# The expert stage of an SSM, mixture-of-experts and attention kernel: convolution on GpSimd, routing weights by DMA

### Which function is being tuned?

```python
xn = layernorm(x)
# SSM branch, front part
proj = rmsnorm(xn, norm_w) @ W_in.T                  # 256 channels of x_branch, 256 of gate
xc = silu(depthwise_conv(x_branch, conv_w) + conv_b) # 4 taps along time, causal, per channel
dt = soft_clamp(softplus(xc @ W_dt.T + b_dt), 0.001, 0.1, 0.5)
Bp, Cp = xc @ W_B.T, xc @ W_C.T                      # the recurrence follows in the next stage
# mixture of experts: 16 experts 64 wide, top 4 of 2 of 4 groups, and 2 shared ones
h = silu(xn @ gate_w.T) * (xn @ up_w.T)
combine = scatter(tidx, 2.5 * normalised sigmoid scores)   # tokens x 16
g = silu(sum_e combine[:, e] * (h[e] @ down_w[e].T) + shared)
```

### Which lines change?

Each chunk's input projection is now formed once (two products) and kept in SBUF. GpSimd multiplies it by the four taps, shifted in time, and adds them up. The routing weights go to DRAM as 16 rows of 512 tokens and come back by four DMAs that repeat each row over 64 partitions; the spread products and the bf16 split are gone. VectorE weights expert pair j-1 right after it has multiplied pair j, and the down product of pair j is issued after the gate and up products of pair j+2. The widths and all that hangs on them are done for the chunk whose experts are running, the convolution for the next one.

The diff, cut to its core:

```diff
+                if has_routing(kk):
+                    wait(cT_ok, cT_ok.at(k1))
+                    sp.dma_start(scratch["cs"][bass.ds(k1 * E_ALL, E_ALL), :], cT[:]).then_inc(c_st.sem, 16)
...
-                    wait(xc_ok, xc_ok.at(k1))
+                    wait(c_st, c_st.at(k1))
+                    if has_rows(kk):
+                        wait(hid_ok, hid_ok.at(k, 0))
+                    for i in range(2):
+                        for h in range(2):
+                            sp.dma_start(cb[h * 64:(h + 1) * 64, 1 - p, i * 4:i * 4 + 4],
+                                         scratch["cs"][bass.ds(k1 * E_ALL + i * 8, 8), :].rearrange(
+                                             "(j h) t -> h j t", h=2)[h:h + 1].broadcast_to([64, 4, MT])).then_inc(
+                                                 cb_ld[i].sems[1 - p], 16)
...
+            def convolve(k, c, t, n):
+
+                shifted = xi[:, c, t * B:t * B + MT]
+                ready(tap_ok, tap_ok.at(k, n))
+                pool.tensor_scalar(tap[:] if t else acc[:, c], shifted, taps[:, c, t:t + 1], None,
+                                   ALU.mult).then_inc(tap_ok.sem, 1)
+                if t:
+                    pool.wait_ge(tap_ok.sem, tap_ok.at(k, n + 1))
+                    pool.tensor_tensor(acc[:, c], acc[:, c], tap[:], ALU.add).then_inc(tap_ok.sem, 1)
...
+            def body(k, p, kk):
...
+                for j in range(NJ - 1):
+                    if j == 1 and has_norms(kk):
+                        roots(k + 2)
+                    if not has_routing(kk):
+                        continue
+                    if j == 0:
+                        ready(xi_ok, xi_ok.at(k1))
+                        ready(xc_ok, xc_ok.at(k1, 0))
+                    for c, t, n in (((0, 0, 0), (0, 1, 1)), (), ((0, 2, 3),), ((0, 3, 5),), ((1, 0, 7), (1, 1, 8)),
+                                    ((1, 2, 10),), ((1, 3, 12),), ())[j]:
+                        convolve(k1, c, t, n)
...
-            def gate_up(k, p, j, s):
...
+            def gate_up(k, p, j):
+                s = (p + j) % 2
+                pe.wait_ge(hb_ok.sem, hb_ok.at(k, j - 1))
                 pe.matmul(gu[:, s, 0], gate_w[:, j * P:(j + 1) * P], xnT[:, p], start=True, stop=True)
                 pe.matmul(gu[:, s, 1], up_w[:, j * P:(j + 1) * P], xnT[:, p], start=True,
...
-            def spread(k, p, j):
-
-                if j == 0:
-                    pe.wait_ge(cT_ok.sem, cT_ok.at(k))
-                pe.wait_ge(hid_ok.sem, hid_ok.at(k, j if j else -1))
-                pe.matmul(pc[:], sel[:, j * P:(j + 1) * P], cT[:, p], start=True, stop=True).then_inc(cb_ok.sem, 1)
-
...
+            def project(k):
                 pe.wait_ge(xrT_ok.sem, xrT_ok.at(k))
                 for c in range(2):
-                    for t in range(4):
-                        mm = pe.matmul(gu[:, s, c], conv_w[:, t, c * P:(c + 1) * P],
-                                       xrT[:, p, t * B:t * B + MT], start=(t == 0), stop=(t == 3))
+                    mm = pe.matmul(pair[:, c], w_in[:, c * P:(c + 1) * P], xrT[:], start=True, stop=True)
                 mm.then_inc(cv_ps.sem, 1)
...
+            def body(k, p, kk):
+                k1, k2 = k + 1, k + 2
+                if kk == 0:
+                    pe.wait_ge(w_load, 16 * 3)
+                if has_experts(kk):
+                    gate_up(k, p, 0)
+                if has_rows(kk):
+                    down(k - 1, 1 - p, NJ - 2)
+                if has_experts(kk):
...
+                    widths(k, p, 0)
...
+                    logits_of(k1, 1 - p)
+                if has_experts(kk):
+                    gate_up(k, p, 1)
+                if has_rows(kk):
+                    down(k - 1, 1 - p, NJ - 1)
+                if has_experts(kk):
+                    widths(k, p, 1)
+                    gate_up(k, p, 2)
+                    down(k, p, 0)
+                    pe.wait_ge(fq_ok.sem, fq_ok.at(k, 2))
...
+                    gate_rows(k1)
...
+                    gate_up(k, p, 3)
+                    down(k, p, 1)
...
+                    turn_g(k - 1)
...
+                    gate_up(k, p, 4)
                     down(k, p, 2)
...
+                    gate_up(k, p, 5)
                     down(k, p, 3)
...
+                    turn_xc(k, p)
...
+                    turn_c(k1)
...
+                    gate_up(k, p, 6)
                     down(k, p, 4)
...
+                    turn_xr(k2)
...
+                    gate_up(k, p, 7)
                     down(k, p, 5)
...
+                    project(k2)
...
+                    gate_up(k, p, 8)
                     down(k, p, 6)
...
             def weighted(k, p, j):
-
                 s = (p + j) % 2
+                if j % 4 == 0:
+                    v.wait_ge(cb_ld[j // 4].sems[p], cb_ld[j // 4].at(k, p, 2))
+                v.wait_ge(down_ok.sem, down_ok.at(k, j - 1))
                 v.wait_ge(hb_ok.sem, hb_ok.at(k, j + 1))
-                if j < NJ - 1:
-                    v.wait_ge(cb_ok.sem, cb_ok.at(k, j + 1))
-                    v.wait_ge(down_ok.sem, down_ok.at(k, j - 1))
-                    v.tensor_tensor(hid[:, s], hb[:, s], pc[:], ALU.mult).then_inc(hid_ok.sem, 1)
-                else:
-                    v.sem_inc(hid_ok.sem, 1)
...
-
-                v.wait_ge(cT_ok.sem, cT_ok.at(k, 0))
-                yield link(v.tensor_copy(hi[:], r["c"][:]))
-                yield link(v.tensor_copy(c3[:, :, 0:16], hi[:]))
-                yield link(v.tensor_tensor(r["r1"][:], r["c"][:], c3[:, :, 0:16], ALU.subtract))
-                yield link(v.tensor_copy(hi[:], r["r1"][:]))
-                yield link(v.tensor_copy(c3[:, :, 32:48], hi[:]))
-                yield link(v.tensor_tensor(c3[:, :, 64:80], r["r1"][:], c3[:, :, 32:48], ALU.subtract))
-                v.sem_inc(c3_ok.sem, 1)
...
+
+                for j in range(NJ):
                     if has_experts(kk):
-                        multiplied(k, p, j, 1 - p if j == 6 else p)
...
+                        multiplied(k, p, j)
+                        if j:
+                            weighted(k, p, j - 1)
+                    if j == 0:
+                        if has_norms(kk):
+                            moments_of(k + 2, p)
+                        if kk == -2:
+                            inner_weights()
...
+                        if has_experts(kk):
...
+                            width_rows(k, 0)
+                    if j == 1:
+                        route(5)
+                        if has_experts(kk):
+                            width_rows(k, 1)
+                    if j == 2 or j == 3:
+                        route(10)
+                    if j == 4:
+                        route(DCH + 1)
+                        if has_experts(kk):
+                            softplus(k)
+                    if j == 5 and has_norms(kk):
```

More of the change, by code:

```diff
@@ L126, in expert_phase @@
         w_in = sb("w_in", [P, 2 * DI])
-        taps = sb("taps", [P, 4, DI])
-        conv_w = sb("conv_w", [P, 4, DI])
+        taps = sb("taps", [P, 2, 4])
         dtbc_w = sb("dtbc_w", [P, 2, DI + 2 * NS])
@@ L133, in expert_phase @@
         b_tanh = sb("b_tanh", [P, 1])
-        xc = sb("xc", [P, 2, MT])
+        xi = sb("xi", [P, 2, HALO + MT])
+        acc = sb("acc", [P, 2, MT])
+        tap = sb("tap", [P, MT])
+        xc = sb("xc", [P, 2, 2, MT])
         G = sb("G", [P, MQ, DI])
@@ L167, in expert_phase @@
         th_ok = cnt("th_ok", 1)
-        c3_ok = cnt("c3_ok", 1, 1)
+        c_ok = cnt("c_ok", 1)
         c_tp = cnt("c_tp", 1)
         cT_ok = cnt("cT_ok", 1, 1)
+        cb_ld = [Alternate(ctx, nc, f"m_cb_ld{i}", 2) for i in range(2)]
         gu_ok = cnt("gu_ok", NJ)
@@ L179, in expert_phase @@
         stats_ok = cnt("stats_ok", 1)
[L180 to L181 removed]
+        DCH = 35
         cv_ps = cnt("cv_ps", 1)
[L184 removed]
+        xi_ok = cnt("xi_ok", 1)
+        tap_ok = cnt("tap_ok", 15, 1)
+        xc_ok = cnt("xc_ok", 2, 1)
         gt_ps = cnt("gt_ps", 1)
@@ L229, in load @@
             def load(kn, slot):
-                sp.dma_start(x_in[:, slot], rows_of_x(kn)).then_inc(x_load.sems[slot], 16)
-            def rows_of_x(kn):
-                return io["x_tm"][bass.ds(kn * MT, MT), :].rearrange("(q p) d -> p q d", p=P)
+                sp.dma_start(x_in[:, slot], io["x_tm"][bass.ds(kn * MT, MT), :].rearrange(
+                    "(q p) d -> p q d", p=P)).then_inc(x_load.sems[slot], 16)
             load(0, 0)
[L236 to L240, removed]
+            for dst, src in ((ident[:], "ident"), (router_w[:], "router_w"), (e_bias[:], "e_bias")):
+                sp.dma_start(dst, io[src]).then_inc(front_load, 16)
+            for dst, src in ((w_in[:], "w_in"), (cols[:, 2:3], "norm_w"), (cols[:, 0:2], "conv_b"),
+                             (taps[:].rearrange("p c t -> p (c t)"), "taps")):
                 sp.dma_start(dst, io[src]).then_inc(inner_load, 16)
```

(175 more changed lines are left out.)

304 lines of the change are left out of this document (98 added, 206 removed).

### Where does the old version spend its time?

The page is one execution under the profiler, slowest core; times in us unless marked ns, Lnnn a source line. Parts: engine busy times, 40 slices in busy tenths (PEclk is TensorE's granted clock), DMA queues, the critical chain, the costliest instruction groups (busy, mean ns, idle before and its releaser), DMA issues. The chain is left out here.

```text
span 1952.5 us, 33078 instructions
## 1 busy us (share of the span) xinstructions
PE 1640.7 (84%) x10712; PEld 972.6 (50%) x10712; DVE 1428.3 (73%) x2937; ACT 1086.5 (56%) x1773; POOL 774.8 (40%) x500
## 2 busy tenths in 40 slices
PE   4799999999999998598988888888888757777766
PEld 2444445444444453355555555555555446656652
DVE  2666666666666665488888888888988747888767
ACT  2333333333333333577888888888887635555534
POOL 1000000100000000577878877887877543334300
PEclk9899999999999999678788888878888878989978
DMA  4233333222333221755555555555555242121002
GB/s 137 86 109 112 116 108 107 102 102 102 117 111 115 97 103 71 154 137 134 145 144 137 142 141 146 145 136 150 141 141 143 70 117 65 43 64 53 13 1 86
DMA packets 257299, 212.11 MB, mean 109 GB/s; under 512 B 21440, under 2 KB 243648, under 8 KB 257184
## 3 DMA queue, kind: packets, MB, share of 16 engines
q1 hardware_dynamic: 257184, 210.69, 36.8%
HBM read 126.72 MB, written 83.89 MB: 108 GB/s over the span
## 5 line engine op out<-in xcount | busy, mean ns | idle before, releaser
L942 POOL TENSOR_TENSOR s_z<-s_a,s_dtb 128x1024 f32<-128x1024 f32 x256 | 596.2, 2367 | 8.6 <-DMA s_dtb<-dt 8.6
L967 PE MATMUL s_U<-s_dtx,s_bd 32*128 32x256 f32 x2048 | 337.5, 453 | 99.0 <-DVE s_h L1133 69.9
L1118 DVE TENSOR_TENSOR s_a<-s_h,s_dA 128x512 f32<-128x512 f32 x512 | 326.9, 679 | 35.3 <-ACT s_dA L1057 35.1
L967 PEld LDWEIGHTS s_U<-s_dtx,s_bd 32*128 32x128 f32 x2048 | 201.2, 210 | 207.7 <-DVE s_h L1133 119.7
L1133 DVE TENSOR_TENSOR s_h<-s_a,s_U 128x512 f32<-128x512 f32 x460 | 293.3, 677 | 0.0
L1057 ACT ACTIVATE s_dA<-s_z 128x512 f32<-128x512 f32 x512 | 286.2, 592 | 12.0 <-DVE s_a L1118 6.2
L1049 ACT ACTIVATE s_z<-s_z 128x1024 f32<-128x1024 f32 x256 | 267.0, 1043 | 5.1 <-POOL s_z L942 5.1
L307 POOL TENSOR_SCALAR m_pt<-m_mv 128x4 f32<-128x4 f32 x16 | 3.7, 230 | 609.5 <-DVE m_mv L638 609.5
L513 ACT ACTIVATE m_sl<-m_gu 128x512 f32<-128x512 f32 x144 | 85.4, 593 | 207.3 <-PE m_gu L327 207.2
L326 PE MATMUL m_gu<-m_xnT,m_gate_w 128*128 128x512 f32 x288 | 159.1, 635 | 46.1 <-DVE m_hb L616 40.1
L1011 PE MATMUL s_Y<-s_h,s_cd 128*32 128x256 f32 x2048 | 188.9, 533 | 0.1
(11 more groups left out here) (188 smaller groups left out, 2502.3 us busy)
## 6 DMA issues: line engine op xcount, KB each, us to landing
bcd<-m_bcd SPq DMA_DIRECT2D x32, 1024.0 KB, 4.0
s_dtb<-dt SPq DMA_DIRECT2D x256, 128.0 KB, 2.9
s_dtx<-dtx SPq DMA_DIRECT2D x128, 128.0 KB, 3.0
s_bd<-bcd SPq DMA_DIRECT2D x128, 128.0 KB, 3.1
s_cd<-bcd SPq DMA_DIRECT2D x256, 64.0 KB, 2.8
xc<-m_xc SPq DMA_DIRECT2D x16, 512.0 KB, 2.7
G<-m_G SPq DMA_DIRECT2D x16, 512.0 KB, 2.9
dt<-m_dt SPq DMA_DIRECT2D x16, 512.0 KB, 3.0
```

The source lines that it names most:

```text
L942: pool.tensor_tensor(z[:, t % ZR].rearrange("p (n d) -> p n d", n=4), a16[:], dtb[:, j % RING, t % 4].unsqueeze(1).broadcast_to([P, 4, DI] ...
L967: mm = pe.matmul(U[:, t % 2, n // 2, n % 2 * DI:(n % 2 + 1) * DI], bd[r, s, q, n % 2 * P:(n % 2 + 1) * P], dtx[r, s, q], start=True, stop= ...
L1118: v.tensor_tensor(a[:, at], h[:, (t - 1) % HR, at], dA[:, at], ALU.mult).then_inc(v_ok.sem, 1)
```

### What were the times without the change?

| what | value |
|---|---|
| time, median of 3 runs | 1941.05 us (1937.78 to 1941.31) |
| the profiled execution's own time | 1954.34 us |
| its span | 1952.5 us |
| TensorE busy over the span | 1640.7 us (84%) |
| VectorE busy | 1428.3 us (73%) |
| ScalarE busy | 1086.5 us (56%) |
| GpSimd busy | 774.8 us (40%) |

### Did it help?

The edit saved 2.8% of the run time.

The changed kernel takes 1887.55 us (median of 4 runs, 1886.43 to 1888.88) against 1941.18 us before (by now the median of four runs). The ratio is 0.9716, with a 95% interval of 0.9681 to 0.9752: faster by 2.8%, 53.6 us.

What follows compares the result with a forecast made beforehand. The prediction took TensorE to set the pace in the expert stage. 14.5 chunks at 5.5 us saved are 80 us, less about 5 for the last chunk: 1941 - 75 = 1866 us, range 1820 to 1925.

Steps and rivals of the forecast that it cites:

- TensorE is busy for 43 of 46 us per chunk and gives up 5.3 us with the convolution.: Expert stage: TensorE sets the pace; dropping six of eight convolution products, 7.0 us per chunk, saves 5.3 us per chunk.
- The products that spread the routing weights take 3.2 us per chunk, counted as 2.: Expert stage, TensorE: eight spreads take 3.2 us per chunk but overlap their neighbours, so removal was counted as 2 us.
- A chunk goes to 41 us, with 2 us for new waits.: Expert stage: TensorE's busy 36 us with 3.2 us of present waits make 39; 2 for new waits; chunk from 46 to 41.
- the strongest way to a slower kernel: Expert stage: GpSimd's taps and VectorE's two-SBUF-operand operations exclude each other; chunk 48 us, total 1975 us; slower overall 0.11.
- Fourteen GpSimd instructions of at most 1.27 us, 18 us per chunk, in time for their reader.: Convolution on GpSimd: 18 us per chunk fit beside 3 us of roots and are needed only late in the chunk.
- The weights' broadcast is no wait.: Routing weights' DMA: 2 MB more per chunk beside a DMA share of 0.30, with most of a chunk for it.
- 14.5 chunks times the saving.: Expert stage: 14.5 chunks, each saving 5.5 us, give 80 us.
- The last chunk's own widths give back 5 us.: End of the expert stage: the last chunk now carries its own widths, which costs about 5 us of the saving.
- The sum, 75 us.: Whole kernel: 80 us saved over the chunks less about 5 for the last chunk, so 1941 - 75 = 1866 us.

### Why was the prediction right in its direction and 21.6 us short?

The main cause of the gain of 53.6 us (1941.2 to 1887.55 us) is that TensorE, which set the pace, no longer forms the convolution's eight products per chunk but two. With six products of the same size put back, everything else as changed, the kernel took 1959.1 us: the six are worth 71.6 us, more than the whole gain. Two new costs took a large part of what the relief could bring: GpSimd holding up VectorE, worth 57.7 us, and VectorE's loop start, worth 22.2 us. With GpSimd's taps cut to 16 tokens alone the kernel took 1829.9 us, with VectorE's loop written out alone 1865.3 us, and with both 1794.2 us. What the rest of the change is worth (the later down products, the split of the weights gone) was not tried by itself. An estimate: a chunk at full clock took 44.7 us before and 36.7 us with both losses taken away; of these 8.0 us the products put back explain 5.2 and 0.65, which leaves about 2 us.

- *TensorE is busy for 43 of 46 us per chunk and gives up 5.3 us with the convolution.* Right, in kind and size: the steady chunks became 5.2 us longer when the six products came back. That TensorE set the pace shows in the clock too: before, a chunk took 44.7 us at a granted clock of 1.00 and 46.1 to 46.4 us at 0.96.
- *The products that spread the routing weights take 3.2 us per chunk, counted as 2.* Too high for the changed kernel. Eight products of their size, put back, made it 1897.05 us, 9.5 us more and 0.65 us per chunk; the rest fell into TensorE's waits for VectorE.
- *A chunk goes to 41 us, with 2 us for new waits.* Nearly, and in part by luck: nine of thirteen chunk steps took 41.4 to 41.7 us. The 46 us hold what the clock cost before, 1.4 us and more of most chunks; after the change a chunk took 41.4 us at 0.96 as at 1.00. And TensorE, busy for 35.4 us where the forecast had 36, stood still for 6.1 us of a step of 41.5, where it had 5.2. The new waits were no vague lack of room: VectorE's operations with two SBUF operands take longer beside GpSimd's taps. A 128x64 product went from 217 to 1283 ns, and VectorE's busy time per chunk was 35.0 us in a step of 41.5, against 29.1 us in a step of 36.9 with the taps cut to 16 tokens. The forecast held this as the strongest way to a slower kernel, with all of GpSimd's 18 us on top of VectorE's 30 and a chunk of 48 us. The mechanism was there, at about a quarter of that size: 4.6 us per chunk (41.5 against 36.9). The Trainium skill, "SBUF — State Buffer", section "Who interferes with whom", says that a VectorE instruction with two SBUF inputs contends with a GpSimd instruction that reads SBUF, and one with at most one SBUF input, outside the two-port modes, does not. The traces agree with that: the product of an SBUF and a PSUM operand kept its 682 ns. A 128x16 scaling of one SBUF operand was held up as well, 830 ns against 174; whether it ran in such a mode no trace shows.
- *Fourteen GpSimd instructions of at most 1.27 us, 18 us per chunk, in time for their reader.* The bound was wrong, the conclusion right. The multiplication by a tap alone takes 1.56 us, 1.59 us on average, and GpSimd was busy for 27 us per chunk with its roots; still no engine waited for it. The three groups that make up the convolution (busy us, mean ns | idle before):

```profile
L344 POOL TENSOR_SCALAR m_tap<-m_xi,m_taps 128x512 f32<-128x512 f32 x83 | 131.8, 1588 | 19.0 <-POOL m_acc L348 8.9 <-POOL m_acc L344 5.4 <-POOL m_rstd L337 4.7
L348 POOL TENSOR_TENSOR m_acc<-m_acc,m_tap 128x512 f32<-128x512 f32 x83 | 120.7, 1455 | 6.9
L344 POOL TENSOR_SCALAR m_acc<-m_xi,m_taps 128x512 f32<-128x512 f32 x27 | 70.6, 2615 | 151.9 <-ACT m_xi L614 149.0 <-POOL m_acc L348 2.9
```

- *The weights' broadcast is no wait.* Nobody waited for the weights themselves. But 2 MB per chunk and the stores behind it fill the DMA engines across the turn of a chunk (a share of 1.06 in 15 us around one), and VectorE stood still for longer at its loop start for it; with a sixteenth of the broadcast's bytes the share there was 0.38 and the kernel took 1877.1 us, 10.4 less.
- *14.5 chunks times the saving.* This step failed: it took all chunks to be alike. Chunks 2 to 11 are run by a loop of two chunks. Where VectorE's program jumps back to the loop's first instruction, it stands still for 4.5 and 2.9 us, waiting for nothing that the profile shows, and a packet on an instruction queue begins in each of these pauses; four chunks take 46.8 to 47.1 us, 5.3 us more than the others, 21 us in all. With VectorE's program written out the kernel took 1865.3 us and every chunk from the first to the thirteenth 41.3 to 41.5 us. Before the change, the steps at the loop starts (47.5, 46.3, 46.1, 47.5 us) were like those of other chunks at the same clock, and the instruction queue carried 4 packets in ten chunks against 26 after. Why the old loop needed no refetch was not tried. That the new one has more instructions is not shown: the profile counts 78 on VectorE per chunk against 84 before, waits not included. The Trainium skill, "Runtime: NRT & Kernel Launch", section "Instruction fetch mechanics", says that a taken branch to a target outside of two pages of instructions has to wait for a DMA fetch. The pauses are such as that wait would leave, 3.9 us per turn with the DMA engines at a share of 0.38 and 7.3 us with them full; where the jump's target lay no trace shows.
- *The last chunk's own widths give back 5 us.* Wrong in sign: the first chunk's sum (closed by a silu on ScalarE) came 16.5 us sooner (94.98 against 111.46 us), and the last two chunks took 65.0 us instead of 73.0. Which part of the change did that was not tried.
- *The sum, 75 us.* It takes 5.5 us per chunk, where the forecast's own step from 46 to 41 us is 5.0. In the two profiled executions, the thirteen steps between chunk sums saved 59.5 us without the loop starts, which gave back 21; head and tail saved 24.4 more, where the sum has about 3 for them (one and a half chunks at 5.5 less the 5). That makes 62.9 us of the 67.5 us by which these two executions differ. The medians differ by 53.6 us only, as the profiled execution before lies 13 us above its median. So what the forecast left out at head and tail made up for some 21 of the 33 us that the loop starts and the smaller saving per chunk took, and that the miss of 1887.55 - 1866 = 21.6 us is as large as the loop starts is in part chance.

### What carries over to other kernels?

Before moving element-wise work to an idle GpSimd, list VectorE's operations with two SBUF operands that will run beside it: each can be held up, here by as much as 1.1 us, which is most for small ones (217 to 1283 ns). After rewriting an engine's loop, look at its loop start anew: here it cost nothing before, and 22 us after, more so where large transfers ran across that moment. When a forecast multiplies a saving by a number of turns, leave room for turns that the change makes unlike: the trace of before, where the turns differed with the clock alone, could not show it.

### What did the runs show that I had not expected?

- A loop's jump back cost VectorE 7.3 us of standing still with the DMA engines full, and 3.9 us with these at a share of 0.38. It came in two pauses, the second in the middle of four equal instructions.
- Both engines' losses showed at once: six more products on TensorE cost all their 5.2 us per steady chunk, and of the 5.9 us per chunk by which VectorE's busy time is longer beside the full taps, 4.6 showed in the step. That would fit a chunk that runs through VectorE's stretch (routing beside the taps) and TensorE's stretch (the projection) one after the other; the path itself was not followed. No single engine's busy share (84% of TensorE, 80% of VectorE) told what a saving was worth.
- On GpSimd, multiplying 128x512 numbers by a column of scalars (1.56 us at the least) took longer than adding two such tiles (1.26 us at the least). On 16 tokens, the two took 0.35 and 0.28 us on average.
- The hold-up goes both ways: GpSimd's first tap of a chunk, begun together with a product of two SBUF operands on VectorE that took 2.29 us, took 3.71 us instead of 1.56 (start, length, engine, line).

```profile
348.00 2.29 DVE L699 TENSOR_TENSOR m_bcd<-m_bc,m_mask 128x2048 f32<-128x2048 f32 x1
348.00 3.71 POOL L344 TENSOR_SCALAR m_acc<-m_xi,m_taps 128x512 f32<-128x512 f32 x1 [11.49 <-ACT m_xi L614]
```
